# Attention and expert block in one program: order of the probabilities' transposes, place of the closing norm, and x1 kept in two halves by turns

## Chip, cores, metric

The kernel runs on one core of a Trainium2 chip. The metric is device time in microseconds (us) of one execution.

## What is computed

x has 4 sequences of 512 tokens, 128 features. Attention has 16 heads of 8 features in a band of 16 tokens to either side; the experts' layer has 40 experts, of which the last 8 pass x on, and takes the top 6.

```python
x = x + _layernorm(_L0_attn_ref(_layernorm(x), Wq, bq, Wk, bk, Wv, bv, Wo, bo))
x = x + _layernorm(_L0_ffn_ref(_layernorm(x), classifier_weight, bias, gate_up_proj, down_proj))

# in _L0_ffn_ref, x of 2048 tokens:
scores = softmax(x @ classifier_weight.T)
_, topk_idx = top_k(scores + bias, 6)
w_full = zeros(T, 40) with 2.5 * scores at topk_idx
out = x * w_full[:, 32:].sum(-1, keepdims=True)
for Wgu, Wd, we in 32 experts:
    gate, up = split(x @ Wgu.T, 2)
    out = out + we[:, None] * (silu(gate) * up @ Wd.T)
```

## The kernel before

The program works on one sequence (512 tokens as 4 tiles of 128) at a time, and overlaps sequences. The 32 experts are taken as 16 pairs. A step of the main loop is `step(a, b, late, early)`: `a` is the sequence whose queries, keys, values, scores and probabilities are made, `b` the one whose heads are turned, projected, normed and routed, `late` the one whose experts' pairs 8 to 15 run in slots -8 to -1, and `early` (which is b) the one whose pairs 0 to 7 run in slots 0 to 7. The steps are (1, 0, none, 0), (2, 1, 0, 1), (3, 2, 1, 2), (none, 3, 2, 3), (none, none, 3, none).

Each engine has its own instruction stream, written out by hand: for each slot and phase (0, 1, 2) it looks in a table (`SP_AT`, `PE_AT`, `ACT_AT`, `DVE_AT`, `POOL_AT`, lines 257 to 272) which pieces go there; phase 1 holds the pair's own work. Semaphores alone order the engines among themselves, and each engine runs its stream in order.

A pair is: gate and up products on TensorE (three matmuls of 512 columns each, L1202 to L1204), silu on ScalarE (L666), gate times up on VectorE (L915), times the route weight on GpSimd (`weigh`, L481, one slot later), down product on TensorE five slots later (L1248, in y_ps; L1225 for the last sequence, in halves). Route weights come as broadcast rows by DMAs on SyncE's queue (L349). Six other pieces of the step matter here:

- Scores come in four stages u = 0 to 3 (half of the sequence hf, pair of head groups gp; stages 0 and 2 have hf 0). For each, VectorE finds maxima and subtracts (L831, L836), ScalarE takes the exponential (L632), VectorE transposes (`turn_probs`, L842). The gate product of pair 7 goes to score_ps and waits for all four subtractions.
- `mix_values` (L1157) multiplies probabilities by values, hf 0 at slot 7 phase 1 into work_a, hf 1 at slot -8 phase 2 of the next step into work_b. The second needs `work_b_free`, which is raised once work_b, with the turned y of the sequence before, has been read.
- Then VectorE divides the heads, TensorE turns them (`turn_heads`, slot -7), ScalarE takes them (L636), TensorE projects (L1177), VectorE takes statistics, GpSimd the power -1/2 (`attention_deviations`, L449), VectorE adds to x (`add_attention`, L863), which is loaded a second time into the heads' tile (`load_x_again`, L354, slot -7), then statistics, deviations (L456), ScalarE's norm (x2), TensorE's transpose (`turn_x2`, L1046).
- x1 (the sum after attention), the zero experts' part and the excess are made in one half of carry_kept; a DMA (`keep`, L371, slot 7) copies this half to the other, from which the closing pieces read.
- The closing pieces of sequence e = late: `take_y` and `turn_y` (L1257), `tail_statistics` on VectorE at slot 6 (sum L935, statistics), `tail_deviations` on GpSimd (L486 to L490), `tail_norm` on ScalarE at slot 7 (L565), `tail_residual` on GpSimd (L494), `store` (L359) on SyncE at slot 7.
- For the last sequence these run alone at the end, in two halves where the down products end (L927, L929), with one power for both (L486), four products on VectorE (L942), two small GpSimd operations and four additions on ScalarE (L689).

`keep_clock` (L1042) issues matmuls whose result nobody reads.

## Time and profile before

| | |
|---|---|
| median of 3 runs | 263.0 us (262.85 to 264.34) |
| the profiled execution | 263.33 us |
| its span in the profile | 261.6 us |
| TensorE busy | 236.8 us (91%) |
| VectorE busy | 181.3 us (69%) |
| ScalarE busy | 133.0 us (51%) |
| GpSimd busy | 125.7 us (48%) |
| granted TensorE clock, mean | 0.99 |

The span is what the trace covers; 1.7 us of the device time lie around it. Busy times are sums over an engine's instructions. Times of a row are microseconds from the span's start. In a row of the timeline, "x4" is a run of four instructions and the time is from the first one's start to the last one's end; successive instructions overlap in their pipelines, so the next row can start before this one has ended. The bracket at a row's end is the idle time ahead of it and what ended it.

### The profile page before, as it was taken

How to read it: one execution, taken by the hardware profiler on the slowest of the kernel's cores; microseconds unless marked ns; L12 is line 12 of the kernel's file. 1: busy time of each engine (PE TensorE's matmuls, PEld its weight loads, DVE VectorE, ACT ScalarE, POOL GpSimd, SP SyncE). 2: the span in 40 equal slices, each digit the busy share in tenths (PEclk: the TensorE clock that was granted, in tenths of full speed). 3: DMA queues.
4: the chain of work that ended last, by engine and by line, in shares of the span. 5: the costliest groups of instructions: out<-in, count | busy, mean ns of one | idle time of the engine just before them, and what ended most of it. 6: DMA issues, size and time to landing. Idle time of an engine off the chain costs nothing.

```text
span 261.6 us, 6097 instructions
## 1 busy us (share of the span) xinstructions
PE 236.8 (91%) x2307; PEld 160.5 (61%) x2323; DVE 181.3 (69%) x478; ACT 133.0 (51%) x217; POOL 125.7 (48%) x141
## 2 busy tenths in 40 slices
PE   5999889978999999999989999999897979999980
PEld 2466657555666675666566666666574746888850
DVE  6288988799886739996986389969845753532323
ACT  2366627645854596259545873397323733252211
POOL 4342803006535773452468752732845337586622
PEclk9999999999999999999999999999999999999996
DMA  6941673115671404423567034424482006517301
GB/s 149 210 85 28 141 157 89 31 27 190 192 225 50 156 13 109 139 67 92 151 212 228 30 92 111 118 60 130 135 264 91 3 22 204 186 32 232 100 0 41
DMA packets 39599, 30.04 MB, mean 115 GB/s; under 512 B 17770, under 2 KB 30610, under 8 KB 39570
## 3 DMA queue, kind: packets, MB, share of 16 engines
q1 hardware_dynamic: 38994, 29.32, 40.1%
q0 software_dynamic: 144, 0.26, 0.6%
q8 instruction: 18, 0.29, 0.5%
q10 hardware_dynamic: 432, 0.07, 0.2%
q14 instruction: 11, 0.09, 0.1%
HBM read 22.72 MB, written 1.31 MB: 92 GB/s over the span
## 4 chain that ended last, share of the span: by engine, by line
PE 42%; DVE 28%; ACT 9%; issue 8%; POOL 6%; DMA 3%; SPq 2%; POOLq 0%; ACTq 0%; DVEq 0%
PE y_ps L1248 6%; DVE row_max L831 4%; PE y_ps L1042 3%; DMA heads_out<-in_L_attn_x 3%; DVE probs_t L842 3%; DVE probs L836 3%; DVE pair_sb L915 3%; PE score_ps L1225 3%; PE gate_ps L1202 3%; POOL pair_sb L481 2%; PE gate_ps L1204 2%; PE gate_ps L1203 2%; PE y_ps L1225 2%; DVE q_own_sb L809 2%; SPq L349 2%
## 5 line engine op out<-in xcount | busy, mean ns | idle before, releaser
L481 POOL TENSOR_TENSOR pair_sb<-pair_sb,route_wide 128x512 f32<-128x512 f32 x64 | 81.8, 1285 | 73.3 <-DMA route_wide<-route_dram 31.3
L666 ACT ACTIVATE pair_sb<-gate_ps 128x512 f32<-128x512 f32 x58 | 34.5, 595 | 62.7 <-PE gate_ps L1204 62.3
L1248 PE MATMUL y_ps<-pair_sb,down_t 128*128 128x512 f32 x96 | 50.7, 609 | 0.0
L915 DVE TENSOR_TENSOR pair_sb<-pair_sb,up_even 128x512 f32<-128x512 f32 x32 | 21.9, 685 | 28.7 <-ACT pair_sb L666 20.6
L1202 PE MATMUL gate_ps<-x_hi,gu_hi 128*128 128x512 f32 x58 | 37.8, 652 | 0.4 <-DVE x_lo L908 0.4
L915 DVE TENSOR_TENSOR pair_sb<-pair_sb,up_odd 128x512 f32<-128x512 f32 x32 | 21.8, 680 | 16.7 <-PE up_odd L1204 7.4
L1203 PE MATMUL gate_ps<-x_hi,gu_lo 128*128 128x512 f32 x58 | 22.9, 395 | 0.0
L1204 PE MATMUL gate_ps<-x_lo,gu_hi 128*128 128x512 f32 x58 | 22.9, 395 | 0.0
L842 DVE STREAM_TRANSPOSE probs_t<-probs 128x1024 f32<-128x1024 f32 x16 | 19.1, 1224 | 0.4 <-ACT probs L632 0.4
L831 DVE TENSOR_REDUCE row_max<-score_ps 128x8 f32<-128x512 f32 x28 | 17.9, 680 | 0.7 <-PE score_ps L1099 0.7
L836 DVE TENSOR_TENSOR probs<-score_ps,row_max 128x512 f32<-128x512 f32 x28 | 18.0, 686 | 0.5
L1248 PEld LDWEIGHTS y_ps<-pair_sb,down_t 128*128 128x128 f32 x96 | 16.1, 190 | 3.1 <-issue 0.7
L1202 PEld LDWEIGHTS gate_ps<-x_hi,gu_hi 128*128 128x128 f32 x58 | 11.0, 190 | 11.1 <-issue 10.0
L632 ACT ACTIVATE probs<-probs 128x1024 f32<-128x1024 f32 x16 | 16.5, 1056 | 2.4 <-DVE probs L836 2.1
L1203 PEld LDWEIGHTS gate_ps<-x_hi,gu_lo 128*128 128x128 f32 x58 | 11.0, 190 | 7.0 <-issue 6.7
L1042 PE MATMUL y_ps<-bias_zero,ones_bf 128*128 128x512 bf16 x43 | 12.5, 442 | 2.8 <-POOL bias_zero L428 2.8
L1202 PE MATMUL up_odd<-x_hi,gu_hi 128*128 128x512 f32 x32 | 12.7, 395 | 0.0
L1204 PE MATMUL up_even<-x_lo,gu_hi 128*128 128x512 f32 x32 | 12.6, 395 | 0.0
L1202 PE MATMUL up_even<-x_hi,gu_hi 128*128 128x512 f32 x32 | 12.6, 395 | 0.0
L1203 PE MATMUL up_even<-x_hi,gu_lo 128*128 128x512 f32 x32 | 12.6, 395 | 0.0
L1203 PE MATMUL up_odd<-x_hi,gu_lo 128*128 128x512 f32 x32 | 12.6, 395 | 0.0
L1204 PE MATMUL up_odd<-x_lo,gu_hi 128*128 128x512 f32 x32 | 12.6, 394 | 0.0
(235 smaller groups left out, 471.0 us busy)
## 6 DMA issues: line engine op xcount, KB each, us to landing
route_wide<-route_dram SPq DMA_DIRECT2D x128, 128.0 KB, 3.0
qk_parts<-qk_split SPq DMA_DIRECT2D x36, 68.0 KB, 2.1
carry_kept<-carry_kept SPq DMA_DIRECT2D x4, 514.0 KB, 3.9
heads_out<-in_L_attn_x SPq DMA_DIRECT2D x4, 256.0 KB, 4.2
pair_sb<-in_L_ffn_gate_up_proj SPq DMA_DIRECT2D x4, 256.0 KB, 5.3
route_wide<-in_L_ffn_gate_up_proj SPq DMA_DIRECT2D x4, 256.0 KB, 4.4
v_own<-v_rows SPq DMA_DIRECT2D x48, 18.0 KB, 1.9
x_sb<-in_L_attn_x SPq DMA_DIRECT2D x3, 256.0 KB, 3.6
```

The costliest lines, as they stand in the source:

```text
L481: pool.tensor_tensor(hidden[:, p % HB, :], gated[:, n % GB, :], route_wide[:, n % RING, :], ALU.mult).then_inc(hidden_ready, 1)
L632: act.activation(probs[:, u, :], probs[:, u, :], ACT.Exp, scale=scale).then_inc(probs_ready, 1)
L666: act.activation(silu_sb[:, p % 2, :], gate_bank(e, p), ACT.Silu).then_inc(silu_ready, 1)
L831: last = dve.tensor_reduce(row_max[:, u % 2, i], found(i), AX_X, ALU.max)
L836: dve.tensor_tensor(below, found(i), row_max[:, u % 2, i].unsqueeze(2).broadcast_to([P, HALF, KW]), ALU.subtract).then_inc(shifted_ready, 1)
L842: dve.transpose(probs_t[:, hf, 2 * gp:2 * gp + 2, :], probs[:, u, :].rearrange("p (g c) -> p g c", g=2)).then_inc(probs_t_ready[hf], 1)
L915: dve.tensor_tensor(gated[:, n % GB, :], silu_sb[:, p % 2, :], up_ps[p % 2][:], ALU.mult).then_inc(gated_ready, 1)
L1042: pe.matmul(bank, ones_bf[:], bias_zero[:], start=True, stop=True, skip_group_check=True)
L1202: pe.matmul(ps, w_hi, a_hi, start=start, stop=False)
L1203: pe.matmul(ps, w_lo, a_hi, start=False, stop=False)
L1204: return pe.matmul(ps, w_hi, a_lo, start=False, stop=stop)
L1248: pe.matmul(y_ps[:], down_t[:, p, :], hidden[:, p % HB, :], start=(p == 0), stop=(p == PAIRS - 1)).then_inc(down_done, 1)
```

## The change

It does five things.

1. carry_kept's two halves are used by turns (sequence b in half b % 2). The copy `keep` and its semaphore go. `zero_experts` waits on `work_b_free` for the half to be free, `add_attention` on the residual of two sequences before, `tail_statistics` on the zero experts' part.
2. VectorE's transposes of stages 0 and 1 move to slot 4, ahead of pair 4's product; those of stages 2 and 3 stand at slot 6 ahead of pair 6's. Before, the order was stage 0 at the end of slot 5, stage 2 at slot 6 before the closing statistics, stage 1 behind pair 6's product, stage 3 at slot 7.
3. `tail_statistics` keeps only the sum, at slot 6 behind pair 6, and raises `work_b_free` then; the statistics are `tail_moments`, behind pair 7.
4. Deviations, norm, residual and store of that sequence move to slots -8, -8, -7 and -6 of the next step.
5. For the last sequence, each half has its own moments and power; VectorE subtracts the means, GpSimd makes x1 less its excess in advance (`less_excess`), and VectorE's last operation writes the result. ScalarE's four additions and two small GpSimd operations go.

```diff
-        carry, kept = carry_kept[:, 0], carry_kept[:, 1]
-        x1, zero_part, x1_excess = tiles(carry[:, 0:WIDE]), tiles(carry[:, WIDE:2 * WIDE]), carry[:, 2 * WIDE:]
-        x1_kept, zero_kept, excess_kept = tiles(kept[:, 0:WIDE]), tiles(kept[:, WIDE:2 * WIDE]), kept[:, 2 * WIDE:]
+        def x1(b):
+            return tiles(carry_kept[:, b % 2, 0:WIDE])
+        def zero_part(b):
+            return tiles(carry_kept[:, b % 2, WIDE:2 * WIDE])
+        def x1_excess(b):
+            return carry_kept[:, b % 2, 2 * WIDE:]
...
+        x1_less = ffn_n
...
-        SP_AT = dict(x_again=-7, parts=-3, values=(0, 1, 2, 3), values_second=(-6, -5, -4, -3), x=4, keep=7, store=7)
+        SP_AT = dict(x_again=-7, parts=-3, values=(0, 1, 2, 3), values_second=(-6, -5, -4, -3), x=4, store=-6)
...
-                      exps=((3, 1), (4, 0), (6, 0), (6, 0)), tail_norm=(7, 2))
+                      exps=((3, 1), (4, 0), (6, 0), (6, 0)), tail_norm=(-8, 2))
...
-                      shifts=((1, 1), (2, 2), (3, 2), (5, 0)), queries_01_second=(-5, 2), queries_23_second=(-1, 1), tail_statistics=(6, 0),
-                      probs=((5, 2), (6, 2), (6, 0), (7, 0)))
+                      shifts=((1, 1), (2, 2), (3, 2), (5, 0)), queries_01_second=(-5, 2), queries_23_second=(-1, 1), tail_statistics=(6, 2), tail_moments=(7, 2), last_statistics=(6, 0),
+                      probs=((4, 0), (4, 0), (6, 0), (6, 0)))
...
-                       low_queries=(-4, 0), low_keys=(-4, 2), zero_experts=(1, 2), tail_deviations=(6, 2),
-                       tail_residual=(7, 2))
+                       low_queries=(-4, 0), low_keys=(-4, 2), zero_experts=(1, 2), tail_deviations=(-8, 2),
+                       tail_residual=(-7, 0), last_deviations=(6, 2))
...
-            def keep(b):
-                at_least(sp, res_ready, b)
-                sp.wait_ge(zero_part_ready, b + 1)
-                sp.dma_start(kept, carry).then_inc(kept_in, 16)
...
-                        if late == LAST:
-                            store_last()
-                        else:
-                            store(late)
-                    if b is not None and slot == SP_AT["keep"]:
-                        keep(b)
+                    if late and slot == SP_AT["store"]:
+                        store(late - 1)
+                    if late == LAST and slot == SLOTS[-1]:
+                        store_last()
...
-                at_least(pool, kept_in, 16 * b)
-                pool.tensor_tensor(x1_excess, a_moments[:, :, 0], a_rstd[:], ALU.mult).then_inc(excess_ready, 1)
+                pool.tensor_tensor(x1_excess(b), a_moments[:, :, 0], a_rstd[:], ALU.mult).then_inc(excess_ready, 1)
...
-                at_least(pool, kept_in, 16 * b)
-                pool.tensor_tensor(zero_part, x2[:],
+                at_least(pool, work_b_free, b)
+                pool.tensor_tensor(zero_part(b), x2[:],
...
             def tail_deviations(e):
+                if e == LAST:
+                    for half in range(2):
+                        js = slice(half * HT, (half + 1) * HT)
+                        pool.wait_ge(y_moments_ready, e + 1 + half)
+                        pool.tensor_tensor(y_rstd[:, js], y_var[:, js], minus_half[:, js], ALU.pow).then_inc(y_rstd_ready, 1)
+                    return
...
+            def less_excess():
+                pool.wait_ge(x1_var_ready, NSEQ)
+                pool.tensor_tensor(x1_less, x1(LAST), x1_excess(LAST).unsqueeze(2).broadcast_to([P, TILES, P]),
+                                   ALU.subtract).then_inc(x1_less_ready, 1)
...
-                pool.tensor_tensor(res, x1_kept, ffn_n, ALU.add).then_inc(res_ready, 1)
+                pool.tensor_tensor(res, x1(e), ffn_n, ALU.add).then_inc(res_ready, 1)
...
+                        if late == LAST and at == (1, 0):
+                            less_excess()
+                        if late:
                             if at == POOL_AT["tail_deviations"]:
-                                tail_deviations(late)
-                            if at == POOL_AT["tail_residual"] and late != LAST:
-                                tail_residual(late)
+                                tail_deviations(late - 1)
+                            if at == POOL_AT["tail_residual"]:
+                                tail_residual(late - 1)
+                        if late == LAST and at == POOL_AT["last_deviations"]:
+                            tail_deviations(late)
...
             def tail_norm(e):
                 act.wait_ge(y_rstd_ready, e + 1)
-                if e == LAST:
-                    for j in range(TILES):
-                        act.wait_ge(y_sum_ready, j + 1)
-                        act.activation(res[:, j, :], ffn_n[:, j, :], ACT.Identity,
-                                       bias=y_shift[:, j:j + 1]).then_inc(res_ready, 1)
-                    return
                 normalise(ffn_n, lambda j: ffn[:, j, :], y_rstd, y_shift, ffn_n_ready)
...
+                        if late and at == ACT_AT["tail_norm"]:
+                            tail_norm(late - 1)
...
             def add_attention(b):
                 dve.wait_ge(attn_rstd_ready, b + 1)
                 at_least(dve, x_again_in, 16 * b)
-                at_least(dve, kept_in, 16 * b)
+                at_least(dve, res_ready, b - 1)
...
             def tail_statistics(e):
...
-                dve.wait_ge(kept_in, 16 * (e + 1))
+                dve.wait_ge(zero_part_ready, e + 1)
                 dve.wait_ge(out_done, 16 * (e + 1))
                 if e == LAST:
                     for half in range(2):
                         js = slice(half * HT, (half + 1) * HT)
                         dve.wait_ge(y_turned, e + 1 + half)
-                        ordered(dve.tensor_tensor(ffn[:, js], (turned_y, turned_last)[half][:, js], zero_kept[:, js], ALU.add))
+                        ordered(dve.tensor_tensor(ffn[:, js], (turned_y, turned_last)[half][:, js], zero_part(LAST)[:, js], ALU.add))
                         for j in range(half * HT, (half + 1) * HT):
                             last = dve.bn_stats(y_stats[:, j, :], ffn[:, j, :])
+                        ordered(last)
+                        for j in range(half * HT, (half + 1) * HT):
+                            last = dve.bn_aggr(y_moments[:, j, :], y_stats[:, j, :])
+                        ordered(last)
+                        dve.tensor_scalar(y_var[:, js], y_moments[:, js, 1], EPS, None, ALU.add).then_inc(y_moments_ready, 1)
+                    for j in range(TILES):
+                        last = dve.tensor_scalar(ffn[:, j, :], ffn[:, j, :], y_moments[:, j, 0:1], None, ALU.subtract)
                     ordered(last)
-                    for j in range(TILES):
-                        last = dve.bn_aggr(y_moments[:, j, :], y_stats[:, j, :])
-                    ordered(last)
-                else:
-                    ordered(dve.tensor_tensor(ffn, turned_y, zero_kept, ALU.add))
-                    ordered(statistics(y_stats, y_moments, lambda j: ffn[:, j, :]))
-                with_eps(y_var, y_moments).then_inc(work_b_free, 1)
-                negative_mean(y_neg, y_moments).then_inc(y_moments_ready, 1)
-                if e == LAST:
-                    dve.wait_ge(y_pow_ready, 1)
-                    for j in range(TILES):
-                        dve.scalar_tensor_tensor(out=ffn_n[:, j, :], in0=ffn[:, j, :], scalar=y_rstd[:, j:j + 1],
-                                                 in1=x1_kept[:, j, :], op0=ALU.mult,
-                                                 op1=ALU.add).then_inc(y_sum_ready, 1)
+                    dve.wait_ge(x1_less_ready, 1)
+                    for half in range(2):
+                        dve.wait_ge(y_rstd_ready, e + 1 + half)
+                        for j in range(half * HT, (half + 1) * HT):
+                            dve.scalar_tensor_tensor(out=res[:, j, :], in0=ffn[:, j, :], scalar=y_rstd[:, j:j + 1],
+                                                     in1=x1_less[:, j, :], op0=ALU.mult, op1=ALU.add).then_inc(res_ready, 1)
+                    return
+                ordered(dve.tensor_tensor(ffn, turned_y, zero_part(e), ALU.add))
+                dve.sem_inc(work_b_free, 1)
+
+            def tail_moments(e):
+                ordered(statistics(y_stats, y_moments, lambda j: ffn[:, j, :]))
+                with_eps(y_var, y_moments)
+                negative_mean(y_neg, y_moments).then_inc(y_moments_ready, 1)
...
-                            for u in (0, 2, 1, 3):
+                            for u in range(NSTAGE):
                                 if at == DVE_AT["probs"][u]:
                                     turn_probs(a, u)
...
-                        if late is not None and at == DVE_AT["tail_statistics"]:
+                        if late is not None and at == DVE_AT["last_statistics" if late == LAST else "tail_statistics"]:
                             tail_statistics(late)
+                        if late is not None and late != LAST and at == DVE_AT["tail_moments"]:
+                            tail_moments(late)

```

## Rows read from the trace of the kernel before

**Rows 1.** The page, TensorE: busy us (share of the span), instructions.

```profile
PE 236.8 (91%) x2307; PEld 160.5 (61%) x2323; DVE 181.3 (69%) x478; ACT 133.0 (51%) x217; POOL 125.7 (48%) x141
```

**Rows 2.** Waits of TensorE, whole span: us in total, times, longest.

```profile
PE work_b L1157 <- DVE probs_t L842: 2.3, 2, 1.2
PE score_ps L1046 <- ACT x L565: 1.6, 2, 1.4
PE work_a L1157 <- DVE probs_t L842: 0.8, 2, 0.4
```

**Rows 3.** Timeline, TensorE, step a=2: start, us, instruction xcount [idle before <-releaser].

```profile
126.89 1.30 PE L1157 MATMUL work_a<-v_own,probs_t 128*32 128x36 f32 x128 [0.40 <-DVE probs_t L842]
130.24 0.40 PE L1204 MATMUL up_even<-x_lo,gu_hi 128*128 128x512 f32 x1
131.88 1.31 PE L1157 MATMUL work_b<-v_own,probs_t 128*32 128x36 f32 x128 [1.24 <-DVE probs_t L842]
```

**Rows 4.** The same view and step, VectorE.

```profile
117.03 1.29 DVE L836 TENSOR_TENSOR probs<-score_ps,row_max 128x512 f32<-128x512 f32 x2
120.70 0.69 DVE L915 TENSOR_TENSOR pair_sb<-pair_sb,up_even 128x512 f32<-128x512 f32 x1 [2.38 <-ACT pair_sb L666]
124.42 2.36 DVE L842 STREAM_TRANSPOSE probs_t<-probs 128x1024 f32<-128x1024 f32 x2
126.71 0.65 DVE L935 TENSOR_TENSOR tail_sb<-work_b,carry_kept 128x512 f32<-128x512 f32 x1
129.46 2.36 DVE L842 STREAM_TRANSPOSE probs_t<-probs 128x1024 f32<-128x1024 f32 x2
139.42 0.17 DVE L793 TENSOR_SCALAR a_var<-a_moments 128x4 f32<-128x4 f32 x1
```

**Rows 5.** The same view and step, ScalarE.

```profile
116.27 2.01 ACT L632 ACTIVATE probs<-probs 128x1024 f32<-128x1024 f32 x2
122.78 2.22 ACT L632 ACTIVATE probs<-probs 128x1024 f32<-128x1024 f32 x2
130.64 1.65 ACT L565 ACTIVATE tail_sb<-tail_sb,y_shift,y_rstd 128x128 f32<-128x128 f32 x4 [3.24 <-POOL y_shift L490]
```

**Rows 6.** Timeline of the first step (a=1), VectorE, then TensorE.

```profile
65.19 1.29 DVE L836 TENSOR_TENSOR probs<-score_ps,row_max 128x512 f32<-128x512 f32 x2
67.60 0.69 DVE L915 TENSOR_TENSOR pair_sb<-pair_sb,up_even 128x512 f32<-128x512 f32 x1 [1.13 <-ACT pair_sb L666]
...
72.04 0.80 PE L1202 MATMUL score_ps<-x_hi,gu_hi 128*128 128x512 f32 x1
```

**Rows 7.** Timeline of the step of b=3: ScalarE, SyncE's queue, GpSimd, VectorE, TensorE.

```profile
190.29 0.60 ACT L636 ACTIVATE heads_t<-score_ps 128x512 f32<-128x512 f32 x1 [0.53 <-PE score_ps L1046]
...
191.68 0.59 SPq L354 DMA_DIRECT2D heads_out<-in_L_attn_x  x1
...
193.85 1.02 POOL L449 TENSOR_TENSOR a_rstd<-a_var,minus_half 128x4 f32<-128x4 f32 x1 [3.53 <-DVE a_var L793]
...
196.11 1.13 DVE L863 SCALAR_TENSOR_TENSOR carry_kept<-score_ps,a_rstd,heads_out 128x128 f32<-128x128 f32 x4 [1.71 <-DMA heads_out<-in_L_attn_x]
...
201.94 0.66 PE L1046 MATMUL score_ps<-table_sb,x 128*128 128x128 f32 x4 [1.44 <-ACT x L565]
```

**Rows 8.** Timeline near 98 us: GpSimd, then VectorE.

```profile
97.60 1.29 POOL L481 TENSOR_TENSOR pair_sb<-pair_sb,route_wide 128x512 f32<-128x512 f32 x1 [0.27 <-PE y_ps L1248]
...
98.18 0.88 DVE L885 TENSOR_TENSOR r_score<-r_exp,r_inv 128x160 f32<-128x160 f32 x1
```

**Rows 9.** Timeline of the end, all engines.

```profile
256.23 1.02 POOL L486 TENSOR_TENSOR y_rstd<-y_var,minus_half 128x4 f32<-128x4 f32 x1 [5.39 <-DVE y_neg L796]
...
257.34 1.14 DVE L942 SCALAR_TENSOR_TENSOR tail_sb<-tail_sb,y_rstd,carry_kept 128x128 f32<-128x128 f32 x4 [1.18 <-POOLq L488]
257.43 0.31 POOL L489 TENSOR_TENSOR y_part<-y_neg,y_rstd 128x4 f32<-128x4 f32 x1 [0.18 <-POOL y_rstd L486]
...
258.06 1.28 ACT L689 ACTIVATE tail_sb<-tail_sb,y_shift 128x128 f32<-128x128 f32 x4 [4.32 <-POOL y_shift L490]
```

23 lines of the change are left out of this document (9 added, 14 removed).

## Prediction

> **What bounds the kernel now.** I read the page first. TensorE is busy for 91% of the span [rows 1], so a gain has to come out of places where it stands still, or from the ends of the run. The table of waits for TensorE alone, over the whole span, names few such places [rows 2]: the mixes of probabilities and values (L1157) wait for the transposed probabilities for 2.3 us (second mix, work_b) and 0.8 us (first mix, work_a), twice each, and the transpose of x2 (L1046) waits 1.6 us for ScalarE's norm. The end of the run is different: after the last down products the chain goes VectorE, GpSimd, VectorE, ScalarE, store. Engines' idle times elsewhere are no price. Then I read the timelines of each engine around these places, in the step of a=2 (87 to 141 us), whose pattern repeats 54.2 us later in the step of a=3, and compared them with the first step (a=1) and with the step of b=3.
>
> **The two mixes.** In the middle step the first mix starts at 126.89 after 0.40 us of waiting, and pair 8's products follow; its last up product starts at 130.24 and issues for 0.40, so TensorE is free at 130.64, and the second mix starts at 131.88, 1.24 us later [rows 3]. What is late is VectorE's last pair of transposes, which ends at 129.46 + 2.36 = 131.82 [rows 4]. It is late because between 124.42 and there VectorE does two transposes, the closing statistics (126.71 to 128.86), pair 6's product (about 0.6) and two transposes. Before this VectorE stands idle 2.38 us ahead of pair 4's product, which waits for the silu behind ScalarE's two exponentials [rows 4].
>
> The change puts the transposes of stages 0 and 1 into this hole. The second subtraction of stage 2 begins half way through the group at 117.03 and the next instruction starts about 1.21 after the group's second (117.03 + 1.21 = 118.24). Two transposes take 2.36, and the next instruction starts 2.29 after the first of them (124.42 to 126.71) [rows 4]. Both exponentials are done at 118.28, the first one a microsecond earlier [rows 5], so the transposes run from 118.24 to 120.6 and pair 4's product starts at 120.70 as before: cost nothing, with 0.17 us to spare. If that cover is gone, pair 4's product, the last shift and the gate product of pair 7, which waits for all shifts, come later by what is missing.
>
> After pair 5's product VectorE now has only stages 2 and 3 to turn, from 124.42; the exponentials end at 122.78 + 2.22 = 125.0 [rows 5]. The first mix has its probabilities at 125.6 where TensorE comes at 126.49: gain 0.40. The last transpose ends at 126.8 instead of 131.82, and pair 6's product follows at 126.95, behind its silu. The sum of y and the zero experts' part (0.65) then ends at 128.2 and frees work_b; TensorE wants it for the second mix at 130.64 - 0.40 = 130.24. The wait of 1.24 goes, and nothing takes its place for 2 us. Sum for this step: 1.64. In the step of a=3 both waits are there again, 0.8 - 0.4 = 0.4 and 2.3 - 1.24, about 1.08 [rows 2]: 1.48.
>
> **The first step (a=1)** has no such waits, and a smaller hole: 1.13 us [rows 6]. The stage 2 subtractions end their issue at 65.19 + 1.21 = 66.40, two transposes take 2.29, so pair 4's product starts at 68.69 instead of 67.60 and the last shift ends 1.1 us later, at about 71.9. Pair 7's gate product starts at 72.04 and waits for it [rows 6]. It lies within 0.15 us. I take a loss of 0.1; the bounds are 0 and 0.4.
>
> **Closing statistics and norm.** The moments (2.15 us less the sum, 1.5) move behind pair 7, where VectorE otherwise waits for silu 8. They end at about 130.5. GpSimd's power and shifts take 1.5 us and start there (between pair 7's and 8's weighing), so ScalarE norms from about 132.2, for 1.65 [rows 5], in a hole before silu 9. Behind it wait silu 9 (0.45 late, with TensorE's next need 1.8 us on) and the take of the turned heads, which comes when it did. The residual add on GpSimd, as wide as a weighing (1.29 [rows 8]), now stands between x's deviations (done at 135.5) and pair 8's weighing (done at 138.1); the attention's variance, before at 139.42 + 0.17 [rows 4], arrives at about 137.95. So attention's deviations start up to 1.4 us earlier while TensorE comes 1.64 earlier. Behind them are the addition of x1, its norm and x2's transpose; there the load of x again was the last to arrive, and it is earlier by more (below). Cost nothing.
>
> **The copies.** Four copies of 514 KB on SyncE's queue vanish. Together with the store they stood in front of route rows and of x's second load. In the step of b=3 the queue still has a store that waits for the residual, a copy and two pairs of route rows ahead of it, so the load of x goes out at 191.68, although the heads were turned before 190.29, when ScalarE takes them [rows 7]. It lands about 4.3 later, VectorE's addition starts at 196.11 after 1.71 us of waiting, and at the end of this chain TensorE waits 1.44 us for x2 [rows 7]. With the store moved behind the load, the load goes when the heads are turned: 190.3 - 1.48 = 188.8, landing at 193.2. The next to arrive is the deviation: 193.85 + 1.02 - 1.48 = 193.4 [rows 7]. The addition moves by 2.7, its statistics and the deviation on GpSimd too (the two weighings between, of 1.29 each [rows 8], start behind the first deviation at about 193.6 and end at 196.1, when the statistics do). So x2 comes 2.7 earlier, and TensorE, 1.48 earlier by itself, waits 0.2 instead of 1.44: gain 1.2. The bounds are 0, if another thing holds this chain, and 1.44. In the steps before, the same wait is 1.6 - 1.4 = 0.2 [rows 2]; gain 0.2. The step's later waits hang on this chain and stay.
>
> **The end.** Before, both halves' statistics end at 256.15, the power takes 1.02 from 256.23, four products run from 257.34, two small GpSimd operations (0.31 and 0.2) give the shift, and ScalarE adds it to four tiles from 258.06 to 259.34 [rows 9]. After, each half has its own moments. Half 0's are done at about 255.1 and its power at 256.2. Half 1's variance starts at about 256.2 (the aggregation of two tiles less, one small operation more), its power runs from 256.44 to 257.46. Four subtractions of one tile each lie beside it; no row shows one, but the four products of the same tile with two more operands bound them from above, 1.14 in all [rows 9], thus 256.27 to 257.41 at the latest. (Below, nothing: the power ends later either way.) The last two tiles start at 257.54 (the products started 0.09 behind the power before) and end 0.6 later, half of the four's time, at about 258.2 [rows 9]. Gain 259.34 - 258.2, about 1.1. The store behind stays. The subtraction of x1's excess (on GpSimd, 1.29 by a weighing [rows 8]) lies beside the last down products, when GpSimd has nothing left.
>
> What could undo this is contention of VectorE and GpSimd. When both read, the trace shows it: a product of two tensors in SBUF, 160 columns wide, took 0.88 us, as it could not end before GpSimd's multiply of 97.60 + 1.29 did; it ended 0.17 behind it [rows 8]. But GpSimd's four-column operations at 257.4 to 258.0 did not slow the four products of two such inputs beside them (1.14 in all) [rows 9]. I take the latter, as the power has four columns too.
>
> The Trainium skill, SBUF — State Buffer, "Who interferes with whom", says that VectorE operations with two inputs in SBUF, and tensor_scalar in its two-port mode, share a locked port pair with GpSimd, and that whoever starts first holds it for the whole instruction. By that rule the power would hold the subtractions back for its whole microsecond, and the end would gain next to nothing; the first row agrees with it, the second does not show it.
>
> **Sum.** 1.64 + 1.48 + 1.2 + 0.2 + 1.1 - 0.1 = 5.5 us. The profiled execution took 263.33, so 257.8; it was 0.33 above the median of 263.0, so 257.5.
>
> **Rivals.**
> 1. The port. Half 1's power (256.44 to 257.46) holds VectorE: one subtraction is through, three end at about 258.05, and four products take 1.14 more, to 259.2. The end gains 0.15 instead of 1.1: 258.5. Speaking for it, the stretched 0.88; against it, the undisturbed 1.14.
> 2. The chain of b=3 does not follow, because the load or GpSimd's order holds it: the 1.2 fails, 258.7; with rival 1, 259.7.
> 3. The wait changes its name. The second mix still waits, now for work_b or for pair 8's product, since ScalarE stands in the closing norm; and the attention's chain gives back the rest. What remains is the end: 262 or so, no change that can be measured. Against it, the 2 us of room at work_b.
> 4. Slower: the closing norm gets onto the attention's path. Power, norm and residual take 1.5 + 1.65 + 1.29 = 4.4 us in series across three engines at the start of a step, and GpSimd's queue holds pair 8's weighing and attention's deviations behind them. The residual has 1.8 us of room (ScalarE done at 133.8, x's deviations at 135.5) and the chain 0.7 more; past 2.5 us each microsecond is lost, at three boundaries. It would need the moments 5 us late to give 3 x 2.5 = 7.5 back: 265 or more. Nothing here makes them that late.
>
> **Chances.** Forecast 0.48, rival 1 0.20, rival 2 0.17, rival 3 0.10, rival 4 0.05. Range: 256.6 (the norm chain at its bound, every small loss absent, and 0.5 of shifts that I can't see) to 260.2, which holds the first three. A change under about 1% can't be told from none with this kernel's measurement; faster by over that is below 260.4: 0.48 + 0.20 + 0.17 = 0.85, same 0.10, slower 0.05.
>
> **What would show it.** Right: TensorE's waits at L1157 gone in both middle steps; no hole ahead of pair 4's product on VectorE, and the same start for it relative to pair 4's gate; x's second load issued right at the heads' transpose; the wait at the x2 transpose of b=3 near 0.2; a last result 5 us after the last down products instead of 6. Wrong: a wait at L1157 with another releaser, a longer x2 wait, subtractions that stretch beside the power, or the gate of pair 7 late in the first step.

## The result, and the profile after

| | before | changed |
|---|---|---|
| median of 20 runs each, by turns on one chip | 264.22 us (262.62 to 267.82) | 262.31 us (259.43 to 263.19) |
| ratio, 95% interval | | 0.992 (0.9895 to 0.9946) |
| the profiled execution | 263.33 us | 262.18 us |
| its span | 261.6 us | 260.4 us |

The change gains 0.8% (0.5 to 1.05%): a small gain, clear of none, and well short of the forecast. I had forecast 257.5 us, 2.1% less than 263.0. The page of the changed kernel, its first section, answers to [rows 1]:

```profile
PE 239.0 (92%) x2323; PEld 160.9 (62%) x2323; DVE 183.6 (71%) x482; ACT 131.8 (51%) x213; POOL 126.8 (49%) x141
```

TensorE's busy time reads 236.8 us before and 239.0 now, but the trace of before holds 16 matmul records fewer (2307 against 2323), so the two sums can't be compared. The waits of TensorE over the whole span (us in total, times, longest) answer to [rows 2]:

```profile
PE work_b L1170 <- issue: 1.6, 3, 0.8
PE score_ps L1145 <- DVE probs L840: 1.4, 3, 0.5
PE score_ps L1190 <- ACT heads_t L646: 1.4, 2, 0.9
PE gate_ps L1215 <- ACT pair_sb L676: 0.9, 1, 0.9
...
PE score_ps L1059 <- ACT x L575: 0.3, 1, 0.3
```

The mixes (now L1170) no longer wait for the transposed probabilities, and the wait for x2 (L1059) fell from 1.6 to 0.3. In their place stand three others: the second mix stops for "issue" (1.6), the projection of the heads (L1190) waits for ScalarE's take (1.4), and one gate product (L1215) waits for a silu (0.9).

How much each costs is read by the start of the same gate product in two traces. The table gives the start before, and by how much the other kernels' traces differ from it (negative is earlier). The kernels e1 to e11 are those of the experiments below; e11 is the changed kernel traced once more.

| gate product | before | changed | e1 | e4 | e5 | e6 | e8 | e9 | e10 | e11 |
|---|---|---|---|---|---|---|---|---|---|---|
| first of the run | 50.62 | +1.20 | -0.04 | -0.01 | -0.46 | -0.58 | +1.14 | +0.47 | +2.18 | +0.46 |
| ahead of a=2's mixes | 124.53 | +0.77 | -0.27 | -0.68 | -0.96 | -1.45 | +0.69 | +0.02 | +1.61 | +0.33 |
| behind a=2's second mix | 133.68 | +0.06 | -0.80 | -1.43 | -1.48 | -2.30 | -0.07 | -0.12 | +0.69 | -0.36 |
| behind the projection | 137.80 | +1.21 | -0.69 | -0.99 | -1.48 | -2.30 | +0.36 | -0.13 | +1.87 | +0.50 |
| behind x2 of b=2 | 147.94 | +0.42 | -0.57 | -1.05 | -2.26 | -2.01 | +0.31 | -0.91 | +1.44 | -0.25 |
| behind a=3's second mix | 187.86 | -0.34 | -1.43 | -1.81 | -3.07 | -3.26 | -0.70 | -1.82 | +0.73 | -1.31 |
| behind x2 of b=3 | 202.41 | -1.43 | -1.01 | -1.52 | -4.17 | -3.23 | -1.37 | -2.91 | +0.59 | -2.42 |
| last of the run | 246.79 | -0.26 | -1.04 | -1.57 | -3.21 | -3.27 | -1.40 | -2.95 | +0.55 | -1.25 |

The first line is scatter: the change touches nothing ahead of the first gate product, and its start differs by -0.6 to +2.2 us among these traces; what sets it is not shown. So every effect below is a difference between two lines of one column. Each column is one execution.

**The step of a=2.** TensorE in this step, which answers to [rows 3]:

```profile
127.19 1.31 PE L1170 MATMUL work_a<-v_own,probs_t 128*32 128x36 f32 x128
...
130.89 0.79 PE L1170 MATMUL work_b<-v_own,probs_t 128*32 128x36 f32 x67
132.51 0.74 PE L1170 MATMUL work_b<-v_own,probs_t 128*32 128x36 f32 x61 [0.82 <-issue]
...
138.10 1.16 PE L1190 MATMUL score_ps<-wo_sb,heads_t 128*128 128x128 f32 x8 [0.89 <-ACT heads_t L646]
```

Both waits for the transposes are gone, as forecast. But the second mix stops behind its 67th product for 0.82 us, and the projection is held for 0.89. The two mixes gain 0.71 instead of 1.64 (from +0.77 to +0.06; the first of them gains 0.45 of it, as forecast), and the projection gives back 1.15 (to +1.21). VectorE, GpSimd and ScalarE in this step:

```profile
125.19 2.37 DVE L846 STREAM_TRANSPOSE probs_t<-probs 128x1024 f32<-128x1024 f32 x2
...
131.24 0.16 DVE L800 TENSOR_SCALAR y_neg<-y_moments 128x4 f32<-128x4 f32 x1
```

```profile
132.60 1.27 POOL L478 TENSOR_TENSOR pair_sb<-pair_sb,route_wide 128x512 f32<-128x512 f32 x1 [2.17 <-DMA route_wide<-route_dram]
133.83 1.01 POOL L489 TENSOR_TENSOR y_rstd<-y_var,minus_half 128x4 f32<-128x4 f32 x1
...
135.20 0.20 POOL L491 TENSOR_TENSOR y_shift<-y_part,carry_kept 128x4 f32<-128x4 f32 x1
```

```profile
135.44 1.65 ACT L575 ACTIVATE tail_sb<-tail_sb,y_shift,y_rstd 128x128 f32<-128x128 f32 x4 [4.54 <-POOL y_shift L491]
136.99 0.57 ACT L676 ACTIVATE pair_sb<-gate_ps 128x512 f32<-128x512 f32 x1
137.47 0.58 ACT L646 ACTIVATE heads_t<-score_ps 128x512 f32<-128x512 f32 x1
```

The moments are done at 131.40. GpSimd could take the power then, but pair 7's weighing stands ahead of it in its queue and waits for its route row until 132.60. So the power starts 2.4 us late, at 133.83, and ScalarE's closing norm at 135.44, not at 132.2 as in my working. There it no longer lies in a hole: silu 9 and the take of the turned heads come behind it. The heads were turned by 136.14 (the row of TensorE's turn starts at 135.54 and takes 0.60), the take starts at 137.47, and the projection waits for it.

**The last step.** ScalarE and TensorE around 234 us:

```profile
233.14 1.65 ACT L575 ACTIVATE tail_sb<-tail_sb,y_shift,y_rstd 128x128 f32<-128x128 f32 x4 [1.91 <-POOL y_shift L491]
234.69 0.57 ACT L676 ACTIVATE pair_sb<-gate_ps 128x512 f32<-128x512 f32 x1
```

```profile
235.32 0.50 PE L1215 MATMUL gate_ps<-x_hi,gu_hi 128*128 128x512 f32 x1 [0.91 <-ACT pair_sb L676]
```

The norm stands ahead of silu 9, whose input is there at about 232.85 (the last of its gate products starts at 232.45 and takes 0.40). TensorE wants the buffer that this silu reads at 234.41, and gets it at 235.32. So there is about 1.0 us of room beside the silu (0.57), and the norm takes 1.65. Between the starts of pair 9's and pair 10's gate product the shift goes from -1.43 to -0.17: 1.26 us lost in one place, and the same 1.26 in e11's trace (from -2.42 to -1.16). There is no attention in this step, so TensorE comes to a new pair every 2.26 us and has nothing else to do meanwhile.

**The step of b=3** answers to [rows 7]:

```profile
189.95 0.38 SPq L361 DMA_DIRECT2D heads_out<-in_L_attn_x  x1
189.96 0.60 ACT L646 ACTIVATE heads_t<-score_ps 128x512 f32<-128x512 f32 x1 [0.16 <-PE score_ps L1059]
...
191.58 0.59 SPq L366 DMA_DIRECT2D out<-tail_sb  x1
...
193.51 1.02 POOL L447 TENSOR_TENSOR a_rstd<-a_var,minus_half 128x4 f32<-128x4 f32 x1 [1.62 <-DVE a_var L797]
...
194.57 1.12 DVE L867 SCALAR_TENSOR_TENSOR carry_kept<-score_ps,a_rstd,heads_out 128x128 f32<-128x128 f32 x4 [0.50 <-POOL a_rstd L447]
...
200.50 0.66 PE L1059 MATMUL score_ps<-table_sb,x 128*128 128x128 f32 x4 [0.34 <-ACT x L575]
```

The load of x goes out as the heads are turned, the store behind it; the addition is released by the deviation, no longer by the load, and TensorE waits 0.34 for x2 instead of 1.44. From the line of a=3's second mix to that of b=3's x2 the shift goes from -0.34 to -1.43, so 1.09.

**The end** answers to [rows 9]:

```profile
251.17 1.89 PE L1238 MATMUL score_ps<-pair_sb,down_t 128*128 128x256 f32 x8
...
254.93 0.71 POOL L486 TENSOR_TENSOR y_rstd<-y_var,minus_half 128x2 f32<-128x2 f32 x1 [3.35 <-DVE y_var L938]
...
256.09 0.87 DVE L940 TENSOR_SCALAR tail_sb<-tail_sb,y_moments 128x128 f32<-128x128 f32 x4
256.26 0.73 POOL L486 TENSOR_TENSOR y_rstd<-y_var,minus_half 128x2 f32<-128x2 f32 x1 [0.62 <-DVE y_var L938]
256.99 1.14 DVE L946 SCALAR_TENSOR_TENSOR tail_sb<-tail_sb,y_rstd 128x128 f32<-128x128 f32 x4
```

From the end of the last down products (251.17 + 1.89 = 253.06) to the last result (256.99 + 1.14 = 258.13) it takes 5.07 us. Before it was 259.34 - 253.32 = 6.02. Gain 0.95. The subtractions ended at 256.96, beside a power that ran from 256.26 to 256.99; each took 0.28, the first, which began ahead of the power, as long as the three beside it, and the power took 0.73 where the first half's, with no subtraction beside it, took 0.71. So the power did not hold them.

**The account in the trace:** opening +1.20; first step -0.43; a=2's mixes -0.71, its projection +1.15, to b=2's x2 -0.79; to behind a=3's second mix -0.76 (0.74 of it the two mixes); b=3 -1.09; last step +1.17 (the 1.26 less 0.09 won elsewhere); end -0.95. Sum -1.2, which is 261.6 to 260.4. The opening is scatter. Without it the trace has 1.46 between the first and the last gate product and 0.95 at the end, 2.4 us in all; the ratio of 0.992 makes 2.1.

### The profile page after: what moved, and what is told of

Its sections match the earlier page's. It is cut to its first block, busy times and chain, and to the rows that moved or that the text cites. A ratio compares the mean times of both kernels' runs of the same rounds, so it can differ in the third digit from the quotient of the medians.

```text
span 260.4 us, 6105 instructions
## 1 busy us (share of the span) xinstructions
PE 239.0 (92%) x2323; PEld 160.9 (62%) x2323; DVE 183.6 (71%) x482; ACT 131.8 (51%) x213; POOL 126.8 (49%) x141
## 3 DMA queue, kind: packets, MB, share of 16 engines
HBM read 22.72 MB, written 1.31 MB: 92 GB/s over the span
## 4 chain that ended last, share of the span: by engine, by line
PE 52%; SPq 15%; DVE 13%; ACT 5%; POOL 5%; issue 5%; DMA 3%; DVEq 0%; POOLq 0%; ACTq 0%
PE y_ps L1261 9%; SPq L338 8%; SPq L356 4%; PE y_ps L1055 3%; PE gate_ps L1215 3%; PE gate_ps L1216 3%; PE gate_ps L1217 3%; SPq L330 3%; PE score_ps L1055 3%; PE score_ps L1238 2%; DVE pair_sb L919 2%; PE y_ps L1238 2%; PE work_b L1170 2%; DMA route_wide<-route_dram 2%; PE work_a L1170 2%
## 5 line engine op out<-in xcount | busy, mean ns | idle before, releaser
L1215 PE MATMUL gate_ps<-x_hi,gu_hi 128*128 128x512 f32 x58 | 37.7, 651 | 1.3 <-ACT pair_sb L676 0.9
L1215 PEld LDWEIGHTS gate_ps<-x_hi,gu_hi 128*128 128x128 f32 x58 | 11.0, 190 | 12.3 <-issue 10.0
L1215 PE MATMUL up_odd<-x_hi,gu_hi 128*128 128x512 f32 x32 | 12.7, 396 | 0.0
L1215 PE MATMUL up_even<-x_hi,gu_hi 128*128 128x512 f32 x32 | 12.6, 395 | 0.0
```

Of the source, the lines that this page charges most:

```text
L1215: pe.matmul(ps, w_hi, a_hi, start=start, stop=False)
```

## Experiments

Each ran beside the kernel before on the same chip. The median of before in the same job is given with each, as it moved between 263.4 and 264.5; the ratio with its 95% interval is what compares.

**One part alone: the transposes.** e1 is the kernel before with nothing but the transposes moved.

```diff
-                      probs=((5, 2), (6, 2), (6, 0), (7, 0)))
+                      probs=((4, 0), (4, 0), (6, 0), (6, 0)))
-                            for u in (0, 2, 1, 3):
+                            for u in range(NSTAGE):
```

> The kernel before with only the transposes moved to slots 4 and 6. The closing norm stays in slot 7, its statistics behind the transposes of stages 2 and 3. Theory A (the transposes' gain is real, but TensorE's instruction supply takes part of it in the second mix): both waits for transposes vanish, a wait for nothing named (issue) of 0.4 to 0.8 us appears inside the second mix, the gain is 1.0 to 1.8 us against the kernel before. Theory B (the whole change's shortfall lies in this part, for instance because pair 4's product comes later): no gain, or under 0.5. The prediction on record makes 3.0 of it, with nothing inside the mix.

264.26 us against 264.46, ratio 0.9996 (0.9959 to 1.0034): by itself the move is worth nothing that can be measured. Its waits of TensorE say why:

```profile
PE score_ps L1046 <- ACT x L565: 1.4, 1, 1.4
PE work_b L1157 <- issue: 1.2, 3, 0.6
PE work_a L1046 <- ACT x L565: 0.5, 1, 0.5
PE score_ps L1177 <- ACT heads_t L636: 0.5, 1, 0.5
PE score_ps L1046 <- DVE heads_out L849: 0.4, 2, 0.3
```

The 3.1 us of waits for the transposes are gone, and the second mix stops for "issue" (1.2 in three places, 0.63 of it in a=2). TensorE then comes early to the heads' turn, the heads' take and the norm of x, and waits 1.4 for them (before, 0.7). The stops for issue were 0.5 before. Between the first and the last gate product e1 is 1.00 ahead of before, where I had counted 3.0 for these edits; the two kinds of wait take back 1.4 of the difference, and the rest lies in small stretches that no wait of the view names. The traced execution took 262.29, the fastest of e1's 12 and 2 us below their median, so the trace's 1.00 and the median's nothing need not be at odds. The 1.0 to 1.8 of Theory A did not come in the time.

**The two halves, and the new end.** e2 is before with the copy gone and the halves by turns; e3 is e2 with the new end. Both keep the old places of transposes, closing pieces and store.

```diff
-                sp.dma_start(kept, carry).then_inc(kept_in, 16)
...
-                at_least(dve, kept_in, 16 * b)
+                at_least(dve, res_ready, b - 1)
```

> The kernel before with x1 in two halves and no copy; all else as before. Theory A: only SyncE's queue gains, one issue of 0.5 us per step less ahead of x's second load, so the wait for x2 in the step of b=3 falls from 1.4 to about 1; gain 0.3 to 0.8 us. Rival: the 2 MB of copies slowed the route rows too, then GpSimd's waits for route rows fall and the gain is over 1.

> As e2_halves, and the last sequence's closing in the new form (moments and power by halves, means subtracted by VectorE, x1 less its excess made in advance). Between the last down product and the last result before: 6.0 us. Theory A: 0.9 to 1.1 us less than e2_halves. Rival (GpSimd's power holds VectorE back): 0 to 0.3 less.

e2: 263.45, 0.9979 (0.9953 to 1.0005). e3: 261.78, 0.9916 (0.9887 to 0.9945), both against 264.46. The copies' removal is worth 0.6 us by its ratio (its interval goes from no gain to 1.2). The end is worth another 1.7 between medians. e3's own trace shows 0.95 of it (5.07 us from the last down products to the last result, as in the changed kernel); the intervals are wide enough for the rest. The copies and the end together bring as much as the whole change does (0.992). So everything else in it, put together, brings nothing that can be measured.

**All but the closing norm.** e4 is the changed kernel with the closing pieces in slots 6 and 7 of their own step, and the store in slot 7.

```diff
-exps=((3, 1), (4, 0), (6, 0), (6, 0)), tail_norm=(-8, 2))
+exps=((3, 1), (4, 0), (6, 0), (6, 0)), tail_norm=(7, 2))
-... x=4, store=-6)
+... x=4, store=7)
```

> The changed kernel with one part undone: closing statistics, deviations, norm, residual and store of a sequence stay in slots 6 and 7 of their own step. Theory A (the norm in the next step holds ScalarE, and TensorE waits for the take of the turned heads and for silu 9): TensorE's waits for those (1.4 and 0.9 us in all in the changed kernel) vanish, and this kernel is 1 to 2.5 us faster than the changed one, 3 to 4.5 faster than the kernel before. Rival (the move is neutral, the rest has simply no more to give): within 0.5 us of the changed kernel.

262.63 against 264.46, 0.9946 (0.9918 to 0.9974). The losses at the projection and in the last step are gone (the table: behind the projection it has -0.99 where the changed kernel has +1.21), but others stand there, and the 1 to 2.5 us over the changed kernel that Theory A gave did not come. Its timeline shows the norm ahead of silu 8, and VectorE's product of pair 8 behind that:

```profile
130.07 1.66 ACT L576 ACTIVATE tail_sb<-tail_sb,y_shift,y_rstd 128x128 f32<-128x128 f32 x4 [3.35 <-POOL y_shift L492]
131.63 0.57 ACT L677 ACTIVATE pair_sb<-gate_ps 128x512 f32<-128x512 f32 x1
```

```profile
132.23 0.69 DVE L920 TENSOR_TENSOR pair_sb<-pair_sb,up_even 128x512 f32<-128x512 f32 x1 [2.66 <-ACT pair_sb L677]
```

VectorE's division of the heads is queued behind this product, and TensorE waits for it at the heads' turn (1.0 in three places). And x2 of b=3 is late again by 1.3. So in e4 the norm stands ahead of something needed in its old place too. That the division is late by the norm is read from the order of these rows; no run took it alone.

**The store alone in the next step.** e8 is e4 with the store of the sequence behind x's load again.

```diff
-... x=4, store=7)
+... x=4, store=-6)
```

> As e4_all_but_norm, but the store alone stands in slot -6 of the next step, behind x's second load. Theory E (the store, waiting for the residual, holds x's load in SyncE's queue): in the step of b=3 the load goes out when the heads are turned, 0.8 us earlier than in e4_all_but_norm or more, and TensorE's wait for x2 falls from 1.3 to about 0.3; 0.5 to 1.2 us faster than e4_all_but_norm. Rival: another thing holds this chain; no change.

260.56 against 263.44, 0.988 (0.9844 to 0.9916). The wait at b=3's x2:

```profile
200.56 0.66 PE L1059 MATMUL score_ps<-table_sb,x 128*128 128x128 f32 x4 [0.33 <-ACT x L575]
```

It is 1.29 in e4 and 0.33 here, and nothing but the store's place differs. That settles the step of b=3: the store ahead of the load was 1.0 us of this wait. Between the first and the last gate product e8 gains 2.54, e4 1.56.

**Where GpSimd takes the power.** e5 puts the closing deviations ahead of pair 7's weighing.

```diff
-tail_deviations=(-8, 2),
+tail_deviations=(-8, 0),
```

> The changed kernel with GpSimd's closing deviations ahead of pair 7's weighing instead of behind it. In the changed kernel's step a=2 that weighing waits 2.2 us for its route row, the deviations queue behind it, and ScalarE's norm, silu 9 and the take of the heads come late (TensorE waits 0.9 us). Theory C (the route row's wait is the cause): the norm starts 2 us earlier there, the 0.9 us wait at the heads' projection goes; the wait of 0.9 us at a gate product in the last step, where no row was late, stays. Gain 0.5 to 1.0 us against the changed kernel. Rival (the place on ScalarE alone counts): no gain.

260.3 against 263.44, 0.9882 (0.9839 to 0.9925). The wait for the heads' take falls from 1.4 to 0.5, and behind the projection nothing is given back (-1.48, -1.48 in the table; +0.06, +1.21 in the changed kernel). The last step still loses 1.09 there. So the route row that pair 7's weighing waits for is what made the power late, and the norm with it. By the ratios e5 is 1 us faster than the changed kernel (0.9882 and 0.992), but the intervals overlap: the place is shown by the traces, not by the time.

**Where ScalarE takes the norm.** e6 leaves the power where the change has it, and puts the norm behind silu 9 in every step.

```diff
-tail_norm=(-8, 2))
+tail_norm=(-7, 1))
```

> The changed kernel with ScalarE's closing norm behind silu 9 and the take of the turned heads instead of ahead of both. Theory A (ScalarE's in-order queue is where the closing norm costs): the waits for the heads' take (1.4 us in all before, of which 0.5 in the first step stay) and for silu 9 in the last step (0.9) go; gain 1.2 to 2.2 us against the changed kernel, unless the residual, now later, holds attention's deviations on GpSimd, which would show as a longer wait for x2. Rival: those waits hid others; no gain.

260.87 against 263.44, 0.9886 (0.9845 to 0.9928). The loss at the projection and the loss in the last step are both gone (-2.30 and -2.30; -3.23 to -3.27 from b=3's x2 to the last gate). In exchange x2 waits 1.6 us for ScalarE in two places, where it was 0.3; 1.47 of it stands in the step of b=3, whose gain is gone (-3.26 to -3.23). Between first and last gate product it gains 2.69, as e5 does with 2.75: two cures for one cause, each with a remainder.

**The second mix one place later.** e7 moves TensorE's second mix from slot -8 to slot -7.

```diff
-mix_second=(-8, 2), turn_heads=(-7, 2)
+mix_second=(-7, 0), turn_heads=(-7, 2)
```

> The changed kernel with the second mix behind pair 4's down product (0.9 us of TensorE work more between the two mixes). Theory D (TensorE's instructions don't arrive fast enough for two mixes of many short matmuls close together): the stop inside the mix (0.8 and 0.4 us) shrinks or goes in the middle steps. Rival: the stop sits at fixed instructions and stays as it is. The heads come later by up to 0.9 us, so the time itself may not move.

261.1 against 263.44, 0.9898 (0.9854 to 0.9943). None of its mixes stops for "issue". Its profiled execution had a granted clock of 0.7 to 0.8 in a part of the opening and starts its first gate product 4.6 us late, so only differences behind that count: 2.36 us from the first to the last gate product, against 1.46 in the changed kernel. TensorE still waits for the heads' take at a=2's projection (1.12).

**Both cures.** e9 has the power ahead of pair 7's weighing, and in the last step alone the norm behind silu 9. e10 is e9 with the transposes in their old places (the closing sum stays where the change has it).

```diff
-tail_deviations=(-8, 2),
+tail_deviations=(-8, 0),
-                        if late and at == ACT_AT["tail_norm"]:
+                        if late and at == ((-7, 1) if late == LAST else ACT_AT["tail_norm"]):
```

> The changed kernel with GpSimd's closing deviations ahead of pair 7's weighing, and in the last step alone ScalarE's closing norm behind silu 9. Theory A and C together: the waits at the heads' projection in step a=2 (0.9 us) and at a gate product in the last step (0.9 us, 1.3 with what follows) both go; from the first gate product to the last, 3.5 to 4 us less than in the kernel before (the changed kernel: 1.5 less), and 1.5 to 2.5 us faster than the changed kernel. Rival (a further wait takes their place): under 1 us faster than it.

> As e9_both, with the transposes at their old places (the sum of y behind that of stage 1). It shows what the transposes' new places are worth once the closing norm is out of ScalarE's way. Theory A: the two waits for transposes return (about 3 us in all), the stops in the instruction supply go; 1 to 2.5 us slower than e9_both. Rival (the transposes are worth nothing anywhere, as alone in the kernel before): same.

> The changed kernel once more, beside the two above on one chip. It shows how far its waits are the same from one execution to another: the 0.9 us at a gate product in the last step should be there again; the start of the first gate product may differ by 1 us or more, as it did among the runs so far.

e9: 258.46 (257.46 to 260.11) against 264.27, 0.9783 (0.9732 to 0.9833). e10: 262.45, 0.9918 (0.9885 to 0.9951). e11, the changed kernel again: 263.56, 0.9961 (0.9922 to 1.0). e9 beats both kernels: 2.2% below before and 5.1 us below the changed kernel beside it. The two traces account for 1.7 of this 5.1 (their spans are 257.7 and 259.4); e11's traced execution, 261.17, was the fastest of its 12. Where the rest lies is not shown. In e11's trace the two losses are there again: 0.86 at a=2's projection and 1.26 in the last step. GpSimd and ScalarE of e9 in the step of a=2:

```profile
130.86 1.01 POOL L489 TENSOR_TENSOR y_rstd<-y_var,minus_half 128x4 f32<-128x4 f32 x1 [0.17 <-DVE y_neg L800]
131.94 0.20 POOL L490 TENSOR_TENSOR y_part<-y_neg,y_rstd 128x4 f32<-128x4 f32 x1
132.22 0.20 POOL L491 TENSOR_TENSOR y_shift<-y_part,carry_kept 128x4 f32<-128x4 f32 x1
132.72 1.27 POOL L478 TENSOR_TENSOR pair_sb<-pair_sb,route_wide 128x512 f32<-128x512 f32 x1 [0.30 <-DMA route_wide<-route_dram]
```

```profile
132.46 1.65 ACT L575 ACTIVATE tail_sb<-tail_sb,y_shift,y_rstd 128x128 f32<-128x128 f32 x4 [2.27 <-POOL y_shift L491]
134.85 0.60 ACT L676 ACTIVATE pair_sb<-gate_ps 128x512 f32<-128x512 f32 x1 [0.74 <-PE gate_ps L1217]
135.99 0.60 ACT L646 ACTIVATE heads_t<-score_ps 128x512 f32<-128x512 f32 x1 [0.54 <-PE score_ps L1059]
```

The power fills the time that GpSimd spent waiting for the route row. The norm starts at 132.46, close to the 132.2 of my working, and ends in a hole of 0.74 ahead of silu 9. The changed kernel's losses at the projection and in the last step are gone from e9's trace, and its gain from the first to the last gate product is 3.42, just under the 3.5 of Theory A.

e10 gives up much of that: its gain in the trace is 1.63, so 1.8 us less, and its ratio is 0.9918 instead of 0.9783 (4.0 us between the medians). But the wait of 1.24 for the transposes, which I expected back, is not there; only about 0.4 ahead of each first mix is. What is late in e10 is the closing norm:

```profile
132.42 1.46 PE L1170 MATMUL work_b<-v_own,probs_t 128*32 128x36 f32 x128
...
136.09 1.65 ACT L575 ACTIVATE tail_sb<-tail_sb,y_shift,y_rstd 128x128 f32<-128x128 f32 x4 [3.75 <-POOL y_shift L491]
```

The moments stand behind pair 7 in e10 as in e9, so even the old order ends its last transposes in time for the second mix (at 132.37). But the moments come behind those transposes, at 134.4, so the power (134.49) and the norm are late, and again ahead of silu 9 and the heads' take: 1.18 lost at a=2's projection and 0.95 at a=3's (from +0.73 to +1.68), where e9 loses nothing. At the mixes e10 gains more than e9 does (0.92 and 0.70 against 0.14 and 0.88), since e9 has the stops for "issue". So beside the moved moments the transposes' new places are worth their 1.8 us by letting the norm go early, and not by the wait that they were meant to remove. This is read from the two traces. In e1 the same move alone gave 1.0 in the trace and nothing in the time.

## Why the prediction was wrong, point by point

**The closing norm, put at "Cost nothing",** is the step that failed most. It costs 1.15 at a=2's projection and 1.26 in the last step, shown by e5, e6 and e9, which take the one, both, and both away. My working started GpSimd's power "between pair 7's and 8's weighing" at the moment when the moments are done, 130.5. I had not asked what pair 7's weighing itself waits for. It waits for a route row; these rows are issued by SyncE one after another, ten of them in 6.94 us, and in the order of the queue:

```profile
127.53 6.94 SPq L356 DMA_DIRECT2D route_wide<-route_dram  x10
```

Pair 7's weighing could have gone ahead at 130.44, and waited 2.17 for its row. For the last step I worked out nothing at all; there the norm is on time (233.14) and still ahead of a silu, with a norm of 1.65 in about 1.0 us of room.

**"The wait of 1.24 goes, and nothing takes its place"** failed too, by size. The two mixes gave 0.71 in a=2 and 0.74 in a=3, instead of 1.64 and 1.48. The first mixes gave 0.45 and 0.27 where 0.40 each was forecast, the second ones 0.26 and 0.47 where 1.24 and 1.08 were. The wait for the transposes did go, but a stop for "issue" stands behind it: 0.82 in a=2 and 0.38 in a=3, and 1.35 in e9's a=2. e10 shows besides that the closing moments ahead of the last transposes were enough to make this wait: with them moved, the old order has no wait at the second mix. It stood in the trace before as well, in the first step, where no wait covers it, and my working does not mention it:

```profile
77.78 0.79 PE L1157 MATMUL work_b<-v_own,probs_t 128*32 128x36 f32 x67
79.11 0.74 PE L1157 MATMUL work_b<-v_own,probs_t 128*32 128x36 f32 x61 [0.54 <-issue]
```

**The transposes' cover was right:** the first step loses nothing where I had allowed 0.1; its first gate product and the one behind its first mix have the same shift, +1.20. It even gained 0.43, since the 0.54 of stop shown above is absent in this trace. And in a=2 the next pair's product follows the two early transposes at once:

```profile
119.01 2.36 DVE L846 STREAM_TRANSPOSE probs_t<-probs 128x1024 f32<-128x1024 f32 x2
121.47 0.69 DVE L919 TENSOR_TENSOR pair_sb<-pair_sb,up_even 128x512 f32<-128x512 f32 x1
```

**The chain of b=3 was right:** 1.09 where 1.2 was forecast, and rival 2 falls; e4 and e8 show the store's part of it, 1.0, alone. The other small term was under-sized: from the projection to x2 of b=2 the changed kernel gains 0.79 where 0.2 was forecast, and e5 and e9 gain 0.78 there too.

**The end was right:** 0.95 for 1.1. Rival 1 (the port) is not seen there. Two terms of it were off and nearly cancel. The power took 0.73, not 1.02, for a half of two columns, not the four that I gave it. But all four products stand behind the subtractions in VectorE's order and came after the power, 1.14 us, where I had counted the last two alone, about 0.6.

**Rival 3, "the wait changes its name", was nearest**, in time (262) and in kind: ScalarE stands in the closing norm, and the attention's chain gives back the rest. That its number came close is in part luck. It had ScalarE's norm at the second mix, through work_b or pair 8's product, and a chain of b=3 that gives its gain back. The second mix stopped for "issue" instead, ScalarE cost at the projection and in the last step, and b=3 kept its 1.09. I gave it 0.10 because I judged it by the room at work_b only. Rival 4 named the other half of what happened, the closing norm on the attention's path, but for 7.5 us through GpSimd's queue; it was 1.15, through ScalarE's.

**The base.** The profiled execution before, 263.33, lay 0.9 below the median of 20 runs, 264.22. By ratios the forecast was 0.979, and the changed kernel has 0.992; the base explains none of the miss.

**The sum.** In the trace, 4.3 of the forecast 5.5 us are missing: the two mixes 0.93 and 0.74, b=3 0.11, the end 0.15, the norm 1.15 and 1.17, the opening's scatter 1.20, less 0.59 more at b=2 and 0.53 more in the first step than forecast.

## What to carry to other kernels

A small operation that is put "behind" another in an in-order queue starts when that one's own inputs have come, so look up what the neighbour waits for before you give a start time; a moved piece belongs in front of the instruction that waits on a transfer. When a wait goes, look below it for what it hid, above all for stops that the same code shows in a step where the wait is absent. And price an edit together with what stands next: here the same move was worth 1.0 us of the trace in e1 and 1.8 in e9 against e10 (nothing and 4.0 by the medians), and in e9 by another path than the one it was made for.

## Of the hardware, unexpected

**TensorE's instruction supply.** A mix is 128 short products, issued about 10 ns apart (1.31 us for the first one in a=2). In every trace where the second mix stops, it stops behind its 67th record. The DMA traffic view of 129.6 to 129.8 us in the changed kernel shows one packet of 16 KB on an instruction queue:

```profile
q1 hardware_dynamic: 58, 0.06, 93.0%
q8 instruction: 1, 0.02, 36.9%
```

In the table, "packet" is the start of the stretch of 0.2 us in which this view shows it:

| kernel, step | first mix starts | packet | 68th product | stop |
|---|---|---|---|---|
| changed, a=2 | 127.19 | 129.6 | 132.51 | 0.82 |
| changed, a=3 | 180.99 | 183.8 | 186.29 | 0.38 |
| e1, a=2 | 126.16 | 129.0 | 131.65 | 0.63 |
| e4, a=2 | 125.74 | 128.2 | 130.98 | 0.27 |
| e5, a=2 | 125.47 | 128.4 | 130.97 | 1.00 |
| e9, a=2 | 126.50 | 129.4 | 132.32 | 1.35 |

The resumption comes 2.3 to 2.9 us after the packet. The other stops of these kernels in a=2 and a=3 (0.16 to 0.59) lie 2.2 to 3.0 us behind their packet too. In before (packet 129.6, second mix from 131.88), e7 (132.4, from 134.89) and e8 (129.6, from 131.28) the mix starts late enough and there is no stop in a=2. So the wait for the transposes and this stop lay side by side, and removing the first uncovered the second. The Trainium skill, Runtime: NRT & Kernel Launch, "Instruction fetch mechanics", says that instructions are refilled in blocks of 16 KiB and that the cost is mostly hidden. The block size agrees with the packet; in this stretch the cost is not hidden, 0.3 to 1.35 us. That the packet is the cause is read from the times; no run changed the supply alone. e9 with e7's later mix was not tried.

**VectorE beside GpSimd.** A four-column tensor_scalar, usually 0.17 us (131.16 in a=2), took 0.94 in a=3, and ended at 185.90, when GpSimd's weighings from 183.19 on ended (185.88):

```profile
183.19 2.69 POOL L478 TENSOR_TENSOR pair_sb<-pair_sb,route_wide 128x512 f32<-128x512 f32 x2 [2.63 <-DMA route_wide<-route_dram]
...
184.96 0.94 DVE L797 TENSOR_SCALAR y_var<-y_moments 128x4 f32<-128x4 f32 x1
```

The Trainium skill, SBUF — State Buffer, "Who interferes with whom", has tensor_scalar in its two-port mode among what shares a locked port pair with GpSimd; these rows agree; in which mode the instruction ran no view shows. At the end of the run, beside the power, the subtractions (0.28 each, 0.87 for the four) showed nothing of it.
